# A two-layer attention and expert kernel: layer 2's values product ahead of the norm transposes, its second half projected ahead of the low-rank products, all expert masks on VectorE, part of the causal mask over 64 keys

## The chip, the cores and the metric

The kernel runs on one core of one Trainium2 chip. The metric is the time of one execution on the device, in microseconds (us). The core has five engines that run their own instruction streams and wait for each other by semaphores: TensorE (PE in the profile; PEld is its weight load), VectorE (DVE), ScalarE (ACT), GpSimd (POOL), and SyncE (SP), which issues most transfers. TensorE writes to eight PSUM banks, here PB0 to PB7; GpSimd works on SBUF alone.

## The reference

1,024 tokens (4 sequences of 256) of width 256 go through two layers, each an attention and an expert part with a layer norm in front and a residual around it. What matters here is layer 2:

```python
x = x + _L1_attn_ref(_layernorm(x), Wq, bq, Wk, bk, Wv, bv, Wo, bo)   # 16 heads, 4 groups, causal, then @ Wo + bo
x = x + _L1_ffn_ref(_layernorm(x), Wg, W1, W2, W3, A1, B1, A2, B2, A3, B3)

# _L1_ffn_ref: a dense gated network whose weights get a low-rank part of the expert that the router chose
logits = x @ Wg.T;  probs = softmax(logits);  rw, sel = top_k(probs, 2)
base1 = x @ W1.T;   base3 = x @ W3.T
a1_all = einsum('th,erh->ter', x, A1);  a3_all = einsum('th,erh->ter', x, A3)
for k in range(2):
    e = sel[:, k];  mask = one_hot(e, 8)
    x1 = base1 + einsum('ter,efr->tf', mask * a1_all[e], B1)
    x3 = base3 + einsum('ter,efr->tf', mask * a3_all[e], B3)
    x2 = silu(x1) * x3
    out += (x2 @ W2.T + low_rank(x2, A2, B2, mask)) * rw[:, k]
```

In both layers' attention a query sees only the keys up to its own position.

## The kernel before

The tokens lie as 8 tiles of 128; tiles 0 to 3 are half 0 and tiles 4 to 7 half 1, and an expert chunk c is half c (512 tokens, one PSUM bank wide). Precision is kept by splitting every float32 operand into a high and a low part: ScalarE copies the high part (`high`, L535), VectorE (L845) or GpSimd (L384) subtracts to get the low one, and each product is three matmuls (L1328 to L1330). The order of work on every engine is written out by hand; only semaphores tie the engines together.

**Attention.** `attention(l)` runs over n = 0 to 7; a step n treats two groups of heads of one sequence (two steps, st = 2n and 2n+1). TensorE makes scores once with the queries on the partitions, to find the maxima (`scores_late`, `scores_early`), and once with the keys on the partitions, for the exponentials. To the first kind a causal mask is added by matmul: the stationary operand `rotated` picks rows of `causal` and adds a large negative number above the diagonal. As these matmuls use 64 rows of the array, they go in pairs, slot 0 on rows 0 to 63 and slot 1 on rows 64 to 127; each slot needs two of them (c = 0 and 1, L1444 and L1463), one for the queries 0 to 63 and one for 64 to 127, and each writes all 128 keys of each head. VectorE takes the maxima (L903), ScalarE the exponentials (L630), GpSimd zeroes what lies above the diagonal (`causal_zeros`, L427, L441). `values(st)` multiplies by the values (L1532, L1535); `values_out` (L645) copies the product to SBUF, `values_to_tokens` (L1544) transposes it back, and `finish` (L931, L933) divides by the sums.

**The seam of layer 2.** The output projection of half 0 (`attended(0)`, `at_high`, `at_low`, `project(0)`) runs inside step n = 6, and its layer norm starts there: `ln_moments(0)` on VectorE (L851, L854), then `ln(3, (0,))` on GpSimd, the inverse standard deviation (`rstd`, L377, L380), then `ln_norm(3, 0)` on VectorE (L859). In step 7 TensorE transposes the normed half 0 (`to_features(3, 0)`, L1347) ahead of the last two values products. The function `ffn1` goes on with: router product of half 0 (`router(1, 0)`), first low-rank product `lora_down(0, 0)`, `router_to_tokens` (L1637), transposes of half 1 (`attended(1)`), second low-rank product `lora_down(0, 1)`, projection of half 1 (`project(1)`), the two base products of block 0 (`base`), then the masks' broadcast (`spread`, L1872 to L1878), the transposes of half 1's norm, and the first use of the masks (`first_lora`). VectorE follows the same order: the router's choice (`centred_logits` L1198 on, `choose1`), `add_projected(1)` (L885), moments, norm, masks.

**Masks.** For each chunk, the low-rank activations AH and AL are multiplied by the mask of the first choice (k = 0) and by the difference of the two masks (k = 1), for w = 0 (A1) and w = 1 (A3): 16 operations of 128x512. VectorE does the 8 of w = 0 (`lora_masked`, L1247), GpSimd the 8 of w = 1 (`masked_diff`, L516). After them GpSimd makes the low parts of the weight blocks (`w1_low`, L384).

**Expert loop.** 14 blocks (7 per chunk). In block `it`, TensorE runs `first_slot` (base and first-choice low rank into PB0 and PB1), `a2_second_and_down` of the block before, `second_slot` (adds the difference, L1812) and `a2_first`. ScalarE takes the silu of PB0 (L797), VectorE multiplies (XM, L1272), weighs (XK, L1278) and splits.

## Time and profile before

| what | us |
|---|---|
| median of 3 runs (748.64 to 751.05) | 749.58 |
| the profiled execution | 750.78 |
| its span, first to last instruction | 749.0 |
| TensorE busy in the span | 661.1 (88%) |
| VectorE, ScalarE, GpSimd busy | 387.1, 276.2, 228.5 |
| mean granted TensorE clock | 0.962 of full speed |

Stages by the trace: layer 1 attention to about 105 us, its shared experts to 210, its routed experts to 390, layer 2 attention to 491, the seam to about 555, the expert loop to the end. A row of the timeline begins with start and duration, then the engine, the line of the kernel, what was written and read, and how many instructions the row merges; in brackets stands how long the engine sat idle before it and what ended that. In a row of several instructions the duration reaches from the first start to the last end.

### The profile page before, as it was taken

To read this page: it belongs to the slowest core of one execution; us is meant where nothing else is said; L and a number is where in the kernel's file an instruction comes from. 1 tells how busy PE (TensorE), PEld (TensorE's weight loads), DVE (VectorE), ACT (ScalarE), POOL (GpSimd) and SP (SyncE) were. 2 spreads that over 40 slices of the span, in tenths; PEclk is the share of its full clock that TensorE was granted. 3 is DMA by queue.
4 is the path that set the end of the run, shared out by engine and by line. 5 is a ranking of instruction groups with operands and counts; after the bars stand their busy time and mean duration, and the time that the engine had idled before them with its cause. 6 is when DMAs were issued, how large, how long until landed. Compare 5 with 4: busy or idle time off the path is not lost.

```text
span 749.0 us, 10751 instructions
## 1 busy us (share of the span) xinstructions
PE 661.1 (88%) x3873; PEld 478.7 (64%) x3873; DVE 387.1 (52%) x844; ACT 276.2 (37%) x489; POOL 228.5 (31%) x257
## 2 busy tenths in 40 slices
PE   1999978999989999999946999966799999799994
PEld 1756645778756666666635666645578887588873
DVE  7555853753343333333326656738844446944444
ACT  3456544343311212111123566633553333133331
POOL 7023360167002121212253033633512321823210
PEclk9999999999999999999986999989899999999997
DMA  2600028573222221212144000100101211021100
GB/s 78 214 1 2 2 102 361 203 255 107 112 79 39 33 43 30 43 29 44 15 81 144 1 2 2 27 39 0 43 1 52 76 58 69 1 82 45 71 0 29
DMA packets 20595, 48.95 MB, mean 65 GB/s; under 512 B 2368, under 2 KB 13504, under 8 KB 20544
## 3 DMA queue, kind: packets, MB, share of 16 engines
q1 hardware_dynamic: 16464, 43.11, 16.7%
q0 software_dynamic: 4080, 5.15, 4.2%
q8 instruction: 33, 0.54, 0.3%
q14 instruction: 18, 0.15, 0.1%
HBM read 37.82 MB, written 10.43 MB: 64 GB/s over the span
## 4 chain that ended last, share of the span: by engine, by line
PE 76%; DVE 15%; ACT 3%; DMA 2%; issue 2%; POOL 1%; SPq 0%; DVEq 0%; ACTq 0%; POOLq 0%
PE PB L1717 11%; PE PB L1328 11%; PE PB L1330 10%; PE PB L1329 10%; PE PB L1767 7%; PE PB L1812 5%; PE PB L1725 3%; DVE XNP L859 2%; PE PB L1410 2%; PE PB L1532 2%; DVE MX L903 2%; PE PB L1760 2%; PE PB L1492 2%; PE PB L1411 1%; DVE MAl L1247 1%
## 5 line engine op out<-in xcount | busy, mean ns | idle before, releaser
L384 POOL TENSOR_TENSOR W1L<-W1R,W1H 128x1024 fp32r<-128x1024 f32 (+1 forms) x28 | 52.4, 1875 | 120.1 <-ACT W1H L535 120.1
L1717 PE MATMUL PB<-WE,XGT 128*128 x184 | 84.6, 603 | 0.4 <-issue 0.4
L491 POOL DMA_INDIRECT total<-RY,out_row x23 | 36.0, 1566 | 155.8 <-DVE RY L1187 155.8
L903 DVE TENSOR_REDUCE MX<-PB 128x2 f32<-128x512 f32 (+1 forms) x96 | 60.8, 684 | 37.6 <-PE PB L1463 24.6
L735 ACT ACTIVATE RHT<-PB 128x512 f32<-128x512 f32 x23 | 13.7, 597 | 142.0 <-PE PB L1760 142.0
L630 ACT ACTIVATE P<-PB 128x512 f32<-128x512 f32 x96 | 52.1, 595 | 24.2 <-PE PB L1495 20.0
L1767 PE MATMUL PB<-WE,RHT 128*128 x230 | 55.7, 389 | 0.8 <-ACT RHT L735 0.8
L1272 DVE TENSOR_TENSOR XM<-SK,PB 128x512 f32<-128x512 f32 x28 | 19.2, 686 | 71.8 <-PE PB L1330 38.0
L1717 PEld LDWEIGHTS PB<-WE,XGT 128*128 128x128 f32 x184 | 33.9, 193 | 34.9 <-issue 34.7
L535 ACT ACTIVATE XKh<-XK 128x512 fp32r<-128x512 f32 x42 | 26.6, 633 | 76.2 <-DVE XK L1278 74.9
L1347 PE MATMUL PB<-ident,XNP 128*128 128x128 f32 x80 | 16.0, 366 | 42.3 <-DVE XNP L859 42.3
L427 POOL TENSOR_SCALAR_AFFINE_SELECT P<-P 128x256 f32<-128x256 f32 x64 | 26.8, 421 | 77.5 <-ACT P L630 75.4
L1767 PEld LDWEIGHTS PB<-WE,RHT 128*128 128x128 f32 x230 | 41.8, 190 | 12.5 <-issue 7.7
L1347 PEld LDWEIGHTS PB<-ident,XNP 128*128 128x128 f32 x80 | 13.0, 191 | 44.1 <-DVE XNP L859 27.9
L1179 DVE COPY RHT<-PB 128x128 f32<-128x128 f32 x23 | 6.7, 292 | 65.1 <-PE PB L1760 65.1
L845 DVE TENSOR_TENSOR XKl<-XK,XKh 128x512 fp32r<-128x512 f32 x42 | 29.1, 693 | 12.8 <-ACT XKh L535 12.3
L1328 PE MATMUL PB<-XKh,W1H 128*128 128x512 f32 x84 | 33.1, 395 | 2.8 <-DVE XKl L845 1.6
L384 POOL TENSOR_TENSOR WL<-WR,WH 128x768 fp32r<-128x768 f32 x10 | 18.7, 1870 | 47.4 <-ACT WH L535 47.4
L1328 PE MATMUL PB<-XTh,WH 128*128 128x512 f32 x80 | 32.4, 406 | 0.5 <-ACT counts L700 0.5
L1330 PE MATMUL PB<-XKl,W1H 128*128 128x512 f32 x84 | 32.8, 391 | 0.0
L1329 PE MATMUL PB<-XKh,W1L 128*128 128x512 f32 x84 | 32.7, 389 | 0.0
L1329 PE MATMUL PB<-XTh,WL 128*128 128x512 f32 x80 | 31.9, 399 | 0.0
(273 smaller groups left out, 1623.3 us busy)
## 6 DMA issues: line engine op xcount, KB each, us to landing
WE<-in_we SPq DMA_DIRECT2D x16, 960.0 KB, 7.6
W1R<-in_w SPq DMA_DIRECT2D x14, 768.0 KB, 4.3
WR<-in_w SPq DMA_DIRECT2D x10, 384.0 KB, 3.5
slots<-empty SPq DMA_DIRECT2D x1, 2990.0 KB, 11.6
XG<-slots SPq DMA_DIRECT2D x23, 130.0 KB, 2.1
X<-in_x SPq DMA_DIRECT2D x4, 256.0 KB, 4.2
total<-X SPq DMA_DIRECT2D x1, 1024.0 KB, 4.7
X<-total SPq DMA_DIRECT2D x4, 256.0 KB, 3.4
```

The source lines that it names most:

```text
L384: g.tensor_tensor(dst, src, f32(hi), ALU.subtract).then_inc(sem(then), 1)
L491: g.indirect_dma_start(out=total0, out_offset=bass.IndirectOffsetOnAxis(ap=out_row[:, i % 4:i % 4 + 1], axis=0), in_=RY[:, i % 2, :], in_o ...
L630: a.activation(dst(slot), src, ACT.Exp, scale=D ** -0.5).then_inc(sem("exp"), 1)
L845: v.tensor_tensor(dst, src, f32(hi), ALU.subtract).then_inc(sem(then), 1)
L903: v.tensor_reduce(out_(slot), bank_view(PB[A_BANKS[(2 * unit + slot) % 4]][:]), axis=AX.X, op=ALU.max)\
L1328: mm(out_, wh, xh, start=start, stop=False)
L1329: mm(out_, wl, xh, start=False, stop=False)
L1330: return mm(out_, wh, xl, start=False, stop=stop)
L1347: last = nc.tensor.transpose(bank(kt)[:, tsl(t)], XN[:, 4 * h + t, tsl(kt)], ident[:])
L1717: last = mm(PB[3 * (j % 2) + n][:], XGT[:, j % 2, kt, :], cols_of(ev, kt * WGU + n * 512, 512), start=kt == 0, stop=kt == KT - 1)
L1767: last = mm(PB[7][:, 128:128 + H], RHT[:, i % 2, k, :], cols_of(before, KT * WGU + k * H, H), start=k == 0, stop=k == IT0 - 1)
L1812: last = mm(PB[w][:], a_, b_[:, w, 1, et, :], start=False, stop=(et == ET - 1 and b_ is MAl), skip_group_check=True)
```

## The change

1. `masked(...)` replaces both causal additions, in both layers: where the picked queries are 64 to 127 (`i != slot`), only keys 64 to 127 are written, half the columns.
2. In layer 2, `to_features(3, 0)` stands behind both last values products, with its ScalarE and VectorE parts (`xt_high`, `xt_low`) behind the last `values_out` and `finish`. GpSimd's `ln(3, (0,))` moves ahead of the zeroing of step 7.
3. In `ffn1`, `attended(1)` stands ahead of the router, and `project(1)` ahead of `lora_down(0, 1)`. Banks are renamed for it (`xt_bank`, `spread_bank`, the router's banks).
4. `masked_diff` is gone; VectorE does all 16 mask operations of a chunk, in four groups of four (k, w), and the last group of chunk 0 stands behind the first XM. One semaphore, `ma`, counts them.

The core of the diff:

```diff
 def causal_zeros(l):                                   # GpSimd
+                    if l == 1 and n == 7:
+                        ln(3, (0,))
                     on_all_queries(2 * n)
...
-            ln(3, (0,))
             ab_low(1)
             ln(3, (1,))
-            for c in range(NC):
-                masked_diff(c)
-                for it in range(c * FT1 + 1, (c + 1) * FT1 + 1):
-                    if it < NIT1:
-                        w1_low(it)
+            for it in range(1, NIT1):
+                w1_low(it)
...
-                if l == 1:                             # ScalarE
-                    xt_high(3, (0,))
                 values_out(B * G // 2 - 1)
...
+            xt_high(3, (0,))
+            at_high(1)
             router_logits(1, 0)
-            at_high(1)
             lora_high(0, (0,))
...
                         ln_norm(3, 0)                  # VectorE
-                        xt_low(3, (0,))
...
+            def lora_masked(c, k, w):
+                if k == 0 and w == 0:
+                    dve.wait_ge(sem("a_lo"), 4 * c + 4)
+                    if c:
+                        dve.wait_ge(sem("x3_mm"), 2 * FT1 * c)
+                dve.wait_ge(sem("spread_in"), 8 * c + (MASK_D if k else MASK_0))
+                for et in range(ET):
+                    m = MSK[:, et, 2 * k, 4 * c:4 * c + 4, :]
+                    for dst, src in ((MAh, AH), (MAl, AL)):
+                        v.tensor_tensor(dst[:, w, k, et, :], f32(src[:, w, et, :]), m, ALU.mult).then_inc(sem("ma"), 1)
+            xt_low(3, (0,))
             at_low(1)
             centred_logits(0)
...
             ln_norm(3, 1)
-            lora_masked(0)
+            lora_masked(0, 0, 0)
+            lora_masked(0, 0, 1)
             xt_low(3, (1,))
+            lora_masked(0, 1, 0)
...
                         v.tensor_tensor(XM[:, k, :], SK[:, k, :], PB[1][:], ALU.mult).then_inc(sem("x2m"), 1)
+                        if i == 0:
+                            lora_masked(0, 1, 1)
...
-                    lora_masked(1)
+                    lora_masked(1, 0, 0)
+                    lora_masked(1, 0, 1)
+                    down_output(0)
+                    lora_masked(1, 1, 0)
+                    lora_masked(1, 1, 1)
...
+                def masked(bank, slot, i, j, k0):      # TensorE
+                    r, first = rows_of[slot], 64 if i != slot else 0
+                    keys = bank[:].rearrange("p (j k) -> p j k", j=j)[:, :, k0 + first:k0 + 128]
+                    return mm(keys, rotated[r, i, :], causal[r, i, first:].unsqueeze(1).broadcast_to([64, j, 128 - first]),
+                              start=False, stop=(i == 1))
...
-                    if l == 1 and n == 7:
-                        to_features(3, 0)
                     values(2 * n)
                 values(B * G - 1)
+                if l == 1:
+                    to_features(3, 0)
                 values_to_tokens(B * G // 2 - 1)
...
-                        pe.wait_ge(sem("ma_pool" if w else "ma_dve"), 8 * c + 4)
+                        pe.wait_ge(sem("ma"), 16 * c + 4 * w + 4)
...
-                            pe.wait_ge(sem("ma_pool" if w else "ma_dve"), 8 * c + 8)
+                            pe.wait_ge(sem("ma"), 16 * c + 4 * w + 12)
...
+                pe.wait_ge(sem("x_att1"), 4)
+                attended(1)
                 router(1, 0)
                 pe.wait_ge(sem("exp"), 96)
                 lora_down(0, 0)
                 pe.wait_ge(sem("logits_T"), NC + 1)
-                pe.wait_ge(sem("x_att1"), 4)
-                router_to_tokens(1, PB[6], range(4))
-                attended(1)
+                router_to_tokens(1, PB[5], range(4))
+                project(1)
                 lora_down(0, 1)
-                project(1)
```

TensorE from the last scores of the attention to the router, before (NM and HOT are the last scores, P and VAP the values products, XNP the token rows that are transposed, OTS the values' way back, wrh the router):

```order
L1495 MATMUL PB<-NM,HOT 128x256 x4
L1347 MATMUL PB<-ident,XNP 128x128 x8
L1532 MATMUL PB<-P_64,VAP 17x256 x4
L1535 MATMUL PB<-P_54,VAP 17x128 x4
L1532 MATMUL PB<-P_64,VAP 17x256 x4
L1535 MATMUL PB<-P_54,VAP 17x128 x4
L1544 MATMUL PB<-ident,OTS 128x128 x4
L1328 MATMUL PB<-XTh,wrh 8x512
```

and the same place now:

```order
L1488 MATMUL PB<-NM,HOT 128x256 x4
L1525 MATMUL PB<-P_64,VAP 17x256 x4
L1528 MATMUL PB<-P_54,VAP 17x128 x4
L1525 MATMUL PB<-P_64,VAP 17x256 x4
L1528 MATMUL PB<-P_54,VAP 17x128 x4
L1335 MATMUL PB<-ident,XNP 128x128 x8
L1537 MATMUL PB<-ident,OTS 128x128 x4
L1335 MATMUL PB<-ident,XNP 128x128 x8
L1316 MATMUL PB<-XTh,wrh 8x512
```

The eight transposes of half 0 moved behind the values products, and those of half 1 (the second group of eight) moved in front of the router; before they stood behind it and behind `lora_down(0, 0)`.

VectorE from the norm of half 1 to the first weighing of chunk 0, before:

```order
L859 TENSOR_SCALAR XNP<-X,meanvar,rstd 128x256 x4
L1247 TENSOR_TENSOR MAh<-AH,MSK 128x512
L1247 TENSOR_TENSOR MAl<-AL,MSK 128x512
...
L1247 TENSOR_TENSOR MAl<-AL,MSK 128x512
L845 TENSOR_TENSOR XTl<-PB,XTh 128x512 x2
L1272 TENSOR_TENSOR XM<-SK,PB 128x512
L1278 TENSOR_TENSOR XK<-XM,RW 128x512
```

and now:

```order
L1227 TENSOR_TENSOR MAl<-AL,MSK 128x512
L828 TENSOR_TENSOR XTl<-PB,XTh 128x512 x2
L1227 TENSOR_TENSOR MAh<-AH,MSK 128x512
...
L1254 TENSOR_TENSOR XM<-SK,PB 128x512
L1227 TENSOR_TENSOR MAh<-AH,MSK 128x512
L1227 TENSOR_TENSOR MAl<-AL,MSK 128x512
L1227 TENSOR_TENSOR MAh<-AH,MSK 128x512
L1227 TENSOR_TENSOR MAl<-AL,MSK 128x512
L1262 TENSOR_TENSOR XK<-XM,RW 128x512
```

Eight mask operations stand between norm and XTl in both. New are four more between XTl and XM and four between XM and XK.

## Rows read from the trace of the kernel before

**Rows 1.** The page: the chain of work that ended last, by engine.

```profile
PE 76%; DVE 15%; ACT 3%; DMA 2%; issue 2%; POOL 1%; SPq 0%; DVEq 0%; ACTq 0%; POOLq 0%
```

**Rows 2.** Busy time by stretch: PE, PEld, DVE, ACT, POOL, granted clock, DMA share, GB/s.

```profile
497.00:500.00 3.00, 3.00 (x24) 2.12 (x28) 1.16 (x2) 1.19 (x2) 0.00 (x0) 0.50 0.00 0
...
541.00:629.00 88.00, 86.78 (x410) 71.35 (x410) 41.99 (x82) 38.61 (x60) 22.11 (x12) 1.00 0.13 45
```

**Rows 3.** Timeline: the end of layer 2's attention, all engines, by engine.

```profile
488.09 0.38 DVE L854 BATCH_NORM_AGGREGATE meanvar<-stats 128x2 f32<-128x6 f32 x4
490.25 0.42 DVE L933 TENSOR_TENSOR XNP<-PB,rden 128x256 f32<-128x256 f32 x1
493.99 2.86 DVE L859 TENSOR_SCALAR XNP<-X,meanvar,rstd 128x256 f32<-128x256 f32 x4 [3.31 <-POOL rstd L380]
...
491.74 0.89 POOL L427 TENSOR_SCALAR_AFFINE_SELECT P<-P 128x256 f32<-128x256 f32 x2 [0.58 <-ACT P L630]
...
492.91 1.04 POOL L380 TENSOR_TENSOR rstd<-vareps,mhalf 128x4 f32<-128x4 f32 x1
...
501.07 0.60 ACT L645 ACTIVATE OTS<-PB 128x512 f32<-128x512 f32 x1 [1.57 <-PE PB L1535]
...
496.90 1.97 PE L1347 MATMUL PB<-ident,XNP 128*128 128x128 f32 x8 [5.76 <-DVE XNP L859]
```

**Rows 4.** Timeline: from the router's logits to the addition of half 1's projection.

```profile
506.45 0.41 PE L1637 MATMUL PB<-ident,LT 8*128 8x8 f32 x4
...
509.32 0.18 DVE L1198 COPY logits<-PB 128x32 f32<-128x32 f32 x1
...
514.40 1.41 DVE L885 TENSOR_TENSOR X<-X,PB 128x256 f32<-128x256 f32 x4
```

**Rows 5.** Timeline of VectorE, then of GpSimd: half 1's norm and chunk 0's masks.

```profile
519.14 4.71 DVE L859 TENSOR_SCALAR XNP<-X,meanvar,rstd 128x256 f32<-128x256 f32 x4 [0.30 <-POOL rstd L380]
...
525.34 1.64 DVE L1247 TENSOR_TENSOR MAl<-AL,MSK 128x512 fp32r<-128x512 f32 x1
...
530.62 2.89 DVE L1247 TENSOR_TENSOR MAl<-AL,MSK 128x512 fp32r<-128x512 f32 x1
...
535.10 0.68 DVE L1247 TENSOR_TENSOR MAl<-AL,MSK 128x512 fp32r<-128x512 f32 x1
535.71 1.28 DVE L845 TENSOR_TENSOR XTl<-PB,XTh 128x512 fp32r<-128x512 f32 x2
...
524.83 1.60 POOL L516 TENSOR_TENSOR MAl<-AL,MSK 128x512 fp32r<-128x512 f32 x1
...
530.22 4.41 POOL L384 TENSOR_TENSOR W1L<-W1R,W1H 128x1024 fp32r<-128x1024 f32 x2 [0.67 <-ACT W1H L535]
```

**Rows 6.** Timeline: layer 2's first norm on VectorE, without GpSimd's large operations beside it.

```profile
396.59 1.35 DVE L859 TENSOR_SCALAR XNP<-X,meanvar,rstd 128x256 f32<-128x256 f32 x4
```

**Rows 7.** Timeline: ScalarE's table load; PE at a2_first(0) and at block 1's spread.

```profile
541.41 1.28 ACT L774 ACT_TABLE_LOAD   x1
...
543.76 0.39 PE L1328 MATMUL PB<-XKh,W1H 128*128 128x512 f32 x1
...
550.68 0.62 PE L1878 MATMUL PB<-rotated,PX 128*128 128x128 bf16 x8
```

**Rows 8.** Timeline: the border of the chunks; VectorE twice, then PE.

```profile
637.29 0.69 DVE L1247 TENSOR_TENSOR MAh<-AH,MSK 128x512 fp32r<-128x512 f32 x1
...
648.88 0.68 DVE L1272 TENSOR_TENSOR XM<-SK,PB 128x512 f32<-128x512 f32 x1
...
654.71 0.47 PE L1328 MATMUL PB<-XTh,W1H 128*128 128x512 f32 x1 [0.90 <-issue]
```

**Rows 9.** Timeline of PE: one early causal addition, its two pairs.

```profile
459.78 0.39 PE L1463 MATMUL PB<-causal,rotated 64*128 64x512 bf16 x2
...
460.01 0.38 PE L1463 MATMUL PB<-causal,rotated 64*128 64x512 bf16 x2
```

**Rows 10.** The page: VectorE's maxima, both forms; busy, mean ns, idle before, its releaser.

```profile
L903 DVE TENSOR_REDUCE MX<-PB 128x2 f32<-128x512 f32 (+1 forms) x96 | 60.8, 684 | 37.6 <-PE PB L1463 24.6
```

More of the change, by code:

```diff
@@ L234, in xt_bank @@
         def xt_bank(n, h, kt):
-            return PB[4 + kt if n == 3 else 6 + kt if n == 1 and h == 1 else KT * h + kt]
+            return PB[4 + 2 * h + kt if n == 3 else 6 + kt if n == 1 and h == 1 else KT * h + kt]
         SPREAD = [(c, what, k, et) for c in range(NC)
@@ L247, in spread_bank @@
         def spread_bank(n):
-            return PB[4 + n % 4 if n >= 8 else 6 + n % 2]
+            return PB[4 + n % 4 if n >= 8 else 4 + n % 2]
         def lora_bank(c, w, et):
@@ L552, in at_high @@
                     act.wait_ge(sem("at_T"), h * KT + kt + 1)
-                    high(XTh[:, kt, cols(h)], PB[4 + kt][:], "at_hi")
+                    high(XTh[:, kt, cols(h)], PB[4 + 2 * h + kt][:], "at_hi")
             def ab_high(half):
@@ L876, in at_low @@
                     dve.wait_ge(sem("at_hi"), h * KT + kt + 1)
-                    low(XTl[:, kt, cols(h)], PB[4 + kt][:], XTh[:, kt, cols(h)], "at_lo")
+                    low(XTl[:, kt, cols(h)], PB[4 + 2 * h + kt][:], XTh[:, kt, cols(h)], "at_lo")
             def add_projected(h):
@@ L883, in add_projected @@
                     dve.wait_ge(sem("x_bo"), t + 1)
-                    bank = PB[(4 if h else 6) + t // 2 % 2]
+                    bank = PB[6 + t // 2 % 2]
                     v.tensor_tensor(X[:, t, :], X[:, t, :], bank[:, (t % 2) * H:(t % 2) * H + H], ALU.add)\
@@ L1197, in centred_logits @@
                 dve.wait_ge(sem("logits1"), c + 1)
-                chain(v.tensor_copy(logits[:, ts, :], PB[4 if c else 6][:, 0:4 * E].rearrange("p (t e) -> p t e", t=4)))
+                chain(v.tensor_copy(logits[:, ts, :], PB[7 if c else 5][:, 0:4 * E].rearrange("p (t e) -> p t e", t=4)))
                 settle()
@@ L1233, in down_output @@
                 v.tensor_copy(DT1[:, 1, cols(c)], PB[7][:]).then_inc(sem("dt_dve1"), 1)
-            def lora_masked(c):
-                dve.wait_ge(sem("a_lo"), 4 * c + 4)
-                if c:
-                    dve.wait_ge(sem("x3_mm"), 2 * FT1 * c)
-                for w, k in ((0, 0), (0, 1)):
-                    if c and k:
-                        down_output(0)
-                    dve.wait_ge(sem("spread_in"), 8 * c + (MASK_D if k else MASK_0))
-                    for et in range(ET):
-                        m = MSK[:, et, 2 * k, 4 * c:4 * c + 4, :]
-                        for dst, src in ((MAh, AH), (MAl, AL)):
-                            v.tensor_tensor(dst[:, w, k, et, :], f32(src[:, w, et, :]), m, ALU.mult)\
-                             .then_inc(sem("ma_dve"), 1)
+            def lora_masked(c, k, w):
[9 more added lines that the diff above has]
+            xt_low(3, (0,))
             at_low(1)
@@ L1443, in scores_late @@
                         for slot, r in enumerate(rows_of):
-                            last = mm(banks[slot][:].rearrange("p (j k) -> p j k", j=2)[:, :, 128:256], rotated[r, c, :],
-                                      causal[r, c, :].unsqueeze(1).broadcast_to([64, 2, 128]), start=False, stop=(c == 1))
+                            last = masked(banks[slot], slot, c, 2, 128)
                             if c:
@@ L1462, in scores_early @@
                         for slot, r in enumerate(rows_of):
-                            last = mm(banks[slot][:].rearrange("p (j k) -> p j k", j=4), rotated[r, c, :],
-                                      causal[r, c, :].unsqueeze(1).broadcast_to([64, 4, 128]), start=False, stop=(c == 1))
+                            last = masked(banks[slot], slot, c, 4, 0)
                             if c:
@@ L1607, in attended @@
                 pe.wait_ge(sem("att"), 8 * 1 + 4 * h + 4)
-                transpose_half(h, lambda kt: PB[4 + kt], "at_T")
+                transpose_half(h, lambda kt: PB[4 + 2 * h + kt], "at_T")
             def project(h):
@@ L1617, in project @@
                 for t in range(4 * h, 4 * h + 4):
-                    o = PB[(4 if h else 6) + t // 2 % 2][:, (t % 2) * H:(t % 2) * H + H]
+                    o = PB[6 + t // 2 % 2][:, (t % 2) * H:(t % 2) * H + H]
                     for kt in range(KT):
@@ L1918, in ffn1 @@
                 pe.wait_ge(sem("logits_T"), NC + 2)
-                router_to_tokens(1, PB[4], range(4, 8))
+                router_to_tokens(1, PB[7], range(4, 8))
                 for c in range(NC):
```

18 lines of the change are left out of this document (3 added, 15 removed).

## The prediction

> **What bounds the kernel now.** I read the chain of work that ended last first: it is TensorE for three quarters of the span and VectorE for 15% [rows 1]. So a stage is worth what TensorE idles in it. Next the busy time by stretch: in the expert loop TensorE works 86.78 of 88 us at the full clock [rows 2]; nothing on the other engines matters there. What is left is the seam between layer 2's attention and that loop, and the border of the two chunks, so I read those in the timeline. Three things are to be seen. TensorE waits 5.76 us for the norm of half 0, though two values products that need none of it stand behind the transposes; the norm is late because its inverse deviation, whose statistics were done at 488.5, stands on GpSimd behind the last zeroing [rows 3]. TensorE comes back at half clock: 0.50 from 497 to 500, and eight transposes take 1.97 [rows 2, 3]. And VectorE goes slowly where GpSimd runs a large operation beside it: a norm of four tiles takes 4.71 us in the seam and 1.35 elsewhere; a mask operation takes 1.64 beside GpSimd's mask and 0.68 alone; one beside the weights' low part takes 2.89 [rows 5, 6]. VectorE is then the engine for which all wait.
>
> **The sum: the seam.** Times of the profiled execution; what is not named keeps its duration.
>
> *Norm of half 0.* The inverse deviation now follows the statistics at once: one small operation and one of 1.04 [rows 3], ready at 489.8. VectorE is free at 490.7 (490.25 and 0.42 [rows 3]). The four norm operations cost 1.35 alone, 2.86 beside GpSimd [rows 3, 6]; the zeroing runs beside them, so I take 2.3: done at 493.0, not 496.85. The moved step makes the zeroing late: it ended at 492.6 [rows 3], now at about 493.2.
>
> *TensorE up to the way back.* Both values products took 2.2 us at half clock (from the transposes' end at 498.87 to ScalarE's copy at 501.07 [rows 3]), so some 0.8 for the second after the zeroing at full clock: 494.1. Transposes of half 0: half of 1.97, done at 495.1. The way back (`values_to_tokens`) then starts at 495.1; before, one copy of 0.60 after 501.07 [rows 3], so at 501.7. **6.6 us earlier.**
>
> *Router.* Before, it followed the way back without a wait. Now it waits for `finish` (0.7) and for half 0's low part behind it on VectorE (1.28 [rows 5]), with half 1's transposes beside that: 2.2 us given back. Its transposed logits, at 506.45 before [rows 4], come at 502.05, ready at 502.5. But VectorE read them only at 509.32, since the low part of half 1's transposes stood in front, and these stood on TensorE behind the low-rank product [rows 4]. Now that part is over by 499.5. VectorE goes on at 502.5: **6.8 us earlier.**
>
> *Choice, addition, statistics.* The same operations, so the norm of half 1 starts 6.8 before 519.14 [rows 5], at 512.3. The projection that the addition needs now has 24 matmuls of 256 columns behind the logits; at half of 0.231 each (thirty of 512 columns lie between 543.76 and 550.68 [rows 7]) it ends at 505.3, and VectorE adds at 507.6 (514.40 less 6.8 [rows 4]). Hidden with 2.3 us to spare. The low-rank product and the base products behind it end at 510.9, also ahead of need.
>
> *Norm of half 1 and first masks.* With no GpSimd mask beside it the norm takes 1.35, not 4.71 [rows 5, 6]: 513.7. Eight masks at 0.61 each (535.10 to 535.71 [rows 5]): 518.6. Two low parts of XT: 519.8. Before that point was 536.9 (535.71 and two steps).
>
> *Second masks.* Eight more, where VectorE had none: 4.9 us that are new on the path. GpSimd's first weight block starts near 519 and collides with the first four; its pair of operations took 4.41 and held one mask for 2.89 [rows 5]. I charge 2.7 for it (bounds 0, if it comes elsewhere, and 3.7, both operations waited out). Four masks end at 525.0, XM at 525.7, four more at 528.1, then XK, its high and low part: `a2_first(0)` at 530.2 against 543.76 [rows 7].
>
> *Block 1.* Its base needs the silu of the second choice. ScalarE must first do the router's exponential of half 1, with a table load of 1.28 [rows 7] on either side, some 3.4 us after XK's high part at 529.6: 533.0. TensorE waits 1.4 us there, which it did not before. Then 24 matmuls at 0.231: the spread starts at 538.6 against 550.68 [rows 7]. From there TensorE is the bound in both kernels. **12.1 us gained**, less 0.5 for a stretch at half clock, since TensorE is idle in small pieces from 512 to 533: **11.6**.
>
> **The sum: the border.** VectorE starts masks at 637.29 and reaches XM at 648.88 [rows 8]; it did 8 masks slowed by GpSimd's 8 and one copy. Now 16 masks and the copy, 17 steps of 0.61, 10.4: XM at 647.7, 1.2 earlier. TensorE's first low-rank product waits only until 639.8, so it also keeps its clock, but the second slot waits for VectorE anyway. After it TensorE waits for the low part of the next weights until 654.71 [rows 8], a chain that starts with XK; with XK's own 0.2 us of waiting gone this gives **1.4**.
>
> **The sum: the causal part.** Half of the additions get half as long. An early one runs as two pairs, the second 0.23 after the first, about what 512 columns take alone [rows 9]: a pair costs its longer member. In the new shape pair one is (long, short) and pair two (short, long). If they keep their order, the last ends as before, and only slot 0 is ready sooner, by half of 0.21 in an early and of 0.11 in a late addition. VectorE waits 24.6 us for the early ones in 13 places [rows 10], but these waits lie on the path in few of them. Floor 0, ceiling 13 times 0.1; I take **0.5** for both layers.
>
> The Trainium skill, "TensorE: Matmul & The Clock Gate", section "The mechanism", says that matmuls start and end strictly in program order; by it the last of the four can't end sooner and the term is between 0 and the 0.5. "TensorEngine Tiling (Array Packing)", section "Key Properties", says that tiles run independently; by it slot 1 would run ahead, which is the third rival. Rows 9 fit both.
>
> Together 11.6 + 1.4 + 0.5 = 13.5 us. The profiled execution took 750.78, of which 1.8 lie outside the span; its span would be 735.5. Against the median of 749.58, 1.2 below it, **736.1 us**.
>
> **The rivals.**
>
> *1. The clock stays low in the seam (chance 0.2).* TensorE's work from 512 to 533 is broken by waits for VectorE and ScalarE. For it: after 5.76 us idle it got 0.50 for 3 us [rows 2, 3]. Against: the waits are each under 2.5 us. A stretch of 3 us at half clock costs 1.5 us where TensorE is the bound; two, one of them in block 1, cost 3, and half clock in the attention's tail puts 1.5 in front of VectorE's chain. 736.1 + 4 = 740.
>
> *2. GpSimd's low parts and zeroing miss VectorE, or ScalarE runs ahead (0.12).* Then the 2.7 and part of the first norm's 0.9 come back: about 732.8.
>
> *3. The slots run independently in the causal part (0.1).* Then each addition ends after three quarters of its time: 0.107 off each of 8 early and 0.053 off each of 16 late ones, 1.7 a layer, 3.4 in all where TensorE is the bound. 736.1 less 2.9: 733.2.
>
> *4. The seam gains, but a wait I do not see gives back half (0.12).* The place would be block 1: the spread of chunk 1's masks needs VectorE's choice, which needs ScalarE's exponential, which needs the statistics behind eight more masks. I put it at 534.2 for a spread at 538.6, 4.4 us of cover. If the eight masks there ran at 1.56, it would be 7.6 later and the spread 3.2 late; with the collision's upper bound 742.
>
> *5. Slower: VectorE is too slow for 16 masks (0.02).* If a mask costs 1.56 by its own nature (two operands in SBUF, one of them bf16) and not by GpSimd's company, 16 masks cost 15.2 us more in each chunk than I count: 736.1 + 30.4 = 766.5. It decides from 1.03 us per mask on (13.5 divided by 32 is 0.42 above 0.61). Against it stand the mask at 535.10, 0.68 us long with GpSimd done, and the one at 637.29, which started at 0.69 before GpSimd's [rows 5, 8].
>
> *6. The moves do nothing (0.02).* VectorE's chain from the logits on was bound by something that no row shows, so the 6.8 us don't come and only the masks' and the norm's part stays: 742.9.
>
> My own case has the rest, 0.42, with 734 to 738.5 around it.
>
> **How the numbers follow.** The upper end takes in rivals 1 and 4, the lower end 2 and 3 and half of their sum: **731.5 to 742.5**. About 0.3% (2.2 us) is what a measurement of this kernel can tell from no change. Faster by more than that: all but rival 5 and what is like it, 0.96; within it 0.02; slower 0.02.
>
> **What would show it.** Right: no idle of TensorE near 5 us at 491; values products ahead of the transposes; logits read by VectorE near 502.5; half 1's norm about 1.4 long; masks in steps of 0.61 except where the low parts of W1 run; the spread of block 1 near 538.6; XM of chunk 1 about 10.4 after its first mask. Wrong: masks over 1 us with GpSimd idle, TensorE waiting in block 1 for the spread's inputs, a causal addition whose second pair starts sooner than 0.2 us after the first, or a granted clock at 0.5 behind 530.

## The result, and the profile after

The changed kernel took **730.07 us** in the median of 4 runs (728.63 to 731.6), against 749.58 before: ratio 0.9738, 95% interval 0.9707 to 0.977, a gain of 19.5 us where 13.5 was forecast. The profiled execution took 731.6 us, its span is 729.4. Two later series of the same kernel, each beside its own runs of the kernel before, gave 0.9779 (0.976 to 0.9798) and 0.9752 (0.9725 to 0.9778): gains of 16.8 and 18.2 us. So the first series is the largest of three, and part of its surplus is chance: the range's low end of 731.5 stands for a gain of 18.1, and the second series alone would have lain inside it.

The page begins:

```profile
span 729.4 us, 10749 instructions
## 1 busy us (share of the span) xinstructions
PE 653.3 (90%) x3873; PEld 474.2 (65%) x3873; DVE 380.9 (52%) x860; ACT 276.3 (38%) x489; POOL 205.5 (28%) x241
```

TensorE and VectorE work 8 and 6 us less than before. GpSimd has 16 mask operations fewer.

To see where 19.6 us of span went, I cut both traces at the same instructions, TensorE's each time (in brackets where each begins before and now):

| stage | before | after | gain |
|---|---|---|---|
| to the first norm transposes | 17.11 | 17.35 | -0.24 |
| attention, layer 1 (17.11; 17.35) | 88.44 | 87.13 | 1.31 |
| shared block, to the first routed matmul (105.55; 104.48) | 101.54 | 100.35 | 1.19 |
| routed experts (207.09; 204.83) | 195.01 | 194.46 | 0.55 |
| attention, layer 2, to the way back of step 6 (402.10; 399.29) | 87.17 | 85.96 | 1.21 |
| to the way back of step 7 (489.27; 485.25) | 12.45 | 5.20 | 7.25 |
| seam, to the spread in block 1 (501.72; 490.45) | 48.96 | 42.91 | 6.05 |
| expert loop to the end (550.68; 533.36) | 198.32 | 196.04 | 2.28 |

First the end of layer 2's attention in the timeline of the changed kernel; it answers to [rows 3, 4]. L842 is the norm, L380 the inverse deviation, L1335 the transposes, L1537 the way back, L1180 VectorE's read of the logits.

```profile
484.86 1.04 POOL L380 TENSOR_TENSOR rstd<-vareps,mhalf 128x4 f32<-128x4 f32 x1
486.58 2.26 DVE L842 TENSOR_SCALAR XNP<-X,meanvar,rstd 128x256 f32<-128x256 f32 x4
...
489.52 1.09 PE L1335 MATMUL PB<-ident,XNP 128*128 128x128 f32 x8
489.66 0.60 ACT L630 ACTIVATE OTS<-PB 128x512 f32<-128x512 f32 x1 [1.52 <-PE PB L1528]
...
490.45 0.60 PE L1537 MATMUL PB<-ident,OTS 128*128 128x128 f32 x4
...
497.84 0.19 DVE L1180 COPY logits<-PB 128x32 f32<-128x32 f32 x1 [3.31 <-PE PB L1630]
```

The 5.76 us of idle are gone; the eight transposes take 1.09 at full clock instead of 1.97, and the norm is done ahead of them. VectorE reads the logits 12.6 us after the way back of step 6; before it was 20.05 (489.27 to 509.32).

The masks, in the same timeline (L1227 the masks, L1254 XM, L1262 XK), which answer to [rows 5, 7]:

```profile
507.66 1.38 DVE L842 TENSOR_SCALAR XNP<-X,meanvar,rstd 128x256 f32<-128x256 f32 x4 [0.31 <-POOL rstd L380]
...
508.96 0.69 DVE L1227 TENSOR_TENSOR MAh<-AH,MSK 128x512 fp32r<-128x512 f32 x1
...
509.56 0.69 DVE L1227 TENSOR_TENSOR MAl<-AL,MSK 128x512 fp32r<-128x512 f32 x1
...
513.17 0.68 DVE L1227 TENSOR_TENSOR MAl<-AL,MSK 128x512 fp32r<-128x512 f32 x1
513.70 4.10 POOL L384 TENSOR_TENSOR W1L<-W1R,W1H 128x1024 fp32r<-128x1024 f32 x2 [6.08 <-ACT W1H L520]
...
514.97 1.69 DVE L1227 TENSOR_TENSOR MAh<-AH,MSK 128x512 fp32r<-128x512 f32 x1
516.59 1.76 DVE L1227 TENSOR_TENSOR MAl<-AL,MSK 128x512 fp32r<-128x512 f32 x1
518.27 0.68 DVE L1227 TENSOR_TENSOR MAh<-AH,MSK 128x512 fp32r<-128x512 f32 x1
...
519.48 0.68 DVE L1254 TENSOR_TENSOR XM<-SK,PB 128x512 f32<-128x512 f32 x1
...
522.48 0.68 DVE L1262 TENSOR_TENSOR XK<-XM,RW 128x512 f32<-128x512 f32 x1
...
526.67 0.60 ACT L780 ACTIVATE SK<-PB 128x512 f32<-128x512 f32 x1
533.36 0.62 PE L1871 MATMUL PB<-rotated,PX 128*128 128x128 bf16 x8
```

The masks come every 0.60 us, except the two that lie beside GpSimd's low part of the weights, 1.69 and 1.76. TensorE's clock, by stretch (busy time of each engine, then the granted clock):

```profile
497.00:500.00 3.00, 3.00 (x26) 2.62 (x26) 2.04 (x7) 0.83 (x2) 0.00 (x0) 1.00 0.00 0
...
520.00:524.00 4.00, 3.02 (x9) 1.99 (x8) 3.78 (x10) 0.79 (x2) 0.00 (x0) 0.59 0.31 131
524.00:527.00 3.00, 3.00 (x8) 2.32 (x8) 2.01 (x16) 2.96 (x4) 0.00 (x0) 0.50 0.00 0
527.00:530.00 3.00, 3.00 (x13) 2.36 (x13) 2.83 (x12) 1.33 (x2) 0.00 (x0) 0.91 0.00 0
```

The half clock behind the attention [rows 2] is gone; one stretch of it comes at 520.7, behind a wait of 1.64 us for the masks, and ends at about 527.5.

### The profile page after: what moved, and what is told of

It reads as the page before. It is cut to its first block and busy times, and to the rows that moved or that the text cites. A ratio compares the mean times of both kernels' runs of the same rounds, so it can differ in the third digit from the quotient of the medians.

```text
span 729.4 us, 10749 instructions
## 1 busy us (share of the span) xinstructions
PE 653.3 (90%) x3873; PEld 474.2 (65%) x3873; DVE 380.9 (52%) x860; ACT 276.3 (38%) x489; POOL 205.5 (28%) x241
## 5 line engine op out<-in xcount | busy, mean ns | idle before, releaser
L1254 DVE TENSOR_TENSOR XM<-SK,PB 128x512 f32<-128x512 f32 x28 | 19.2, 686 | 72.1 <-PE PB L1318 38.3
L1335 PE MATMUL PB<-ident,XNP 128*128 128x128 f32 x80 | 14.3, 337 | 32.5 <-DVE XNP L842 31.6
L1335 PEld LDWEIGHTS PB<-ident,XNP 128*128 128x128 f32 x80 | 11.5, 174 | 34.8 <-DVE XNP L842 22.1
L1318 PE MATMUL PB<-XTl,WH 128*128 128x512 f32 x80 | 31.4, 392 | 0.0
```

The source lines that it names most:

```text
L1318: return mm(out_, wh, xl, start=False, stop=stop)
```

## The experiments

The stages are those of the table above, with attention 2 counted to the way back of step 7. The ratio is to the kernel before, run on the same chip. The kernels of a group between blank rows shared one chip.

| kernel | median | ratio, interval | att. 1 | att. 2 | seam | rest |
|---|---|---|---|---|---|---|
| causal part alone | 747.18 | 0.9972 (0.995 to 0.9994) | 87.06 | 102.01 | 48.97 | 198.64 |
| all but the causal part | 734.42 | 0.9789 (0.9768 to 0.9811) | 88.41 | 92.66 | 42.82 | 196.07 |
| masks alone | 741.81 | 0.9904 (0.9885 to 0.9923) | 88.70 | 99.00 | 43.36 | 195.93 |
| all but the masks | 737.85 | 0.9853 (0.9828 to 0.9879) | 86.44 | 91.47 | 49.87 | 198.60 |
| | | | | | | |
| changed, again | 731.22 | 0.9779 (0.976 to 0.9798) | 87.32 | 91.17 | 42.85 | 196.02 |
| equal pairs | 730.88 | 0.9773 (0.9759 to 0.9788) | 87.49 | 90.27 | 42.61 | 197.10 |
| late projection | 735.23 | 0.9828 (0.9808 to 0.9848) | 87.27 | 91.42 | 47.14 | 197.05 |
| block 8 early | 730.85 | 0.9782 (0.9758 to 0.9805) | 86.63 | 90.20 | 42.61 | 194.92 |
| | | | | | | |
| changed, third | 730.2 | 0.9752 (0.9725 to 0.9778) | 86.96 | 90.25 | 42.59 | 197.04 |
| inverse deviation late | 736.9 | 0.9838 (0.9805 to 0.9871) | 86.35 | 94.36 | 45.40 | 197.04 |
| transposes first | 734.06 | 0.9798 (0.9772 to 0.9825) | 87.06 | 93.93 | 42.37 | 196.13 |

**The causal part, alone and taken out.** In the kernel before, both additions call the new function:

```diff
+                def masked(bank, slot, i, j, k0):
+                    r, first = rows_of[slot], 64 if i != slot else 0
+                    keys = bank[:].rearrange("p (j k) -> p j k", j=j)[:, :, k0 + first:k0 + 128]
+                    return mm(keys, rotated[r, i, :], causal[r, i, first:].unsqueeze(1).broadcast_to([64, j, 128 - first]),
+                              start=False, stop=(i == 1))
```

> The kernel before with one part of the change, the causal additions over 64 keys, in both layers. Theory: the two slots run independently on their halves of the array, so each addition ends after three quarters of its old time; in the changed kernel's trace both attentions together are 2.3 us shorter (1.1 and 1.2). Expected 747.3 us, an early addition's group 0.50 us long instead of 0.60. Rival A, a pair costs its longer member: 749.1, group unchanged at 0.60. Rival B, all of the 4.0 us by which the changed kernel is ahead at step 6 of layer 2's attention belongs to this part: 745.6.

And in the changed kernel all keys are written again:

```diff
-                    r, first = rows_of[slot], 64 if i != slot else 0
+                    r, first = rows_of[slot], 0
```

> The changed kernel with the causal additions over all 128 keys again. Theory: 2.3 us slower than the changed kernel's 730.1, so 732.4. Rival A (a pair costs its longer member): 730.6. Rival B (4.0 us belong to this part): 734.1. If the clock's fall that the trace before shows at 111 to 114.5 us comes and goes by itself, it may stand in either of these profiles.

Alone it gains 2.1 us by the medians (749.29 beside it; the interval allows 0.4 to 3.7). Its own trace does not show it in layer 2: attention 2 took 102.01 where that of before took 99.62. TensorE had a stretch at half clock there that no other trace has (0.53 from 427.5 to 434.7), and the idle of 5.76 us at the norm was still there. Taken out, the part costs 1.3 us in the first attention and 1.5 in the second, against 0.5 forecast for both. The median of 734.42 is more than that, and closer to the 734.1 of rival B than to the 732.4 that I expected; but no changed kernel ran beside it, and as shares of the kernel before the difference is 0.8 to 3.8 us, by which of the three series is taken.

Part of these stage differences is not the causal part but the clock. Layer 2's attention begins at half clock in every trace, for longer in some than in others, so its stages must be compared at the same granted clock. The first 8 us of it, in all but the causal part and in the third series of the changed kernel:

```profile
401.85:409.85 8.00, 8.00 (x32) 6.70 (x33) 5.05 (x8) 3.75 (x7) 0.00 (x0) 0.79 0.03 11
```

```profile
397.42:405.42 8.00, 8.00 (x32) 6.66 (x33) 5.02 (x8) 3.72 (x7) 0.00 (x0) 0.79 0.00 0
```

From there to the way back of step 6 the first took 86.01 and the second 85.06: 0.95 for the causal part in layer 2. The rest of the 1.5 lies in step 7, where all but the causal part ran at 0.57 from 490 to 494. In layer 1 the three traces without the part took 88.41 to 88.70, the ten with it 86.35 to 87.49: 1.5 in the mean, with a scatter of 1.1 in the ten. So the part is worth from 2.1 us (its median alone) to 2.5 (0.95 and 1.5).

Why it is more than 0.5 is seen in an early addition, first before, then in the changed kernel; the last two rows are the same four matmuls in a window that ends at 456.165, and in one that ends at 456.24.

```profile
459.78 0.60 PE L1463 MATMUL PB<-causal,rotated 64*128 64x512 bf16 x4
```

```profile
456.04 0.50 PE L1411 MATMUL PB<-causal,rotated 64*128 64x512 bf16 x4
...
456.04 0.39 PE L1411 MATMUL PB<-causal,rotated 64*128 64x512 bf16 x2
...
456.04 0.50 PE L1411 MATMUL PB<-causal,rotated 64*128 64x512 bf16 x3
```

The third to start does so 0.13 after the first, the fourth 0.23 after it. By "a pair costs its longer member" both would start 0.23 after it [rows 9], and the four would still take 0.60. They take 0.50. Which one is third, its size tells. These were running on TensorE between 456.17 and 456.20, behind the start of the third and ahead of that of the fourth:

```profile
L1411 PE MATMUL PB<-causal,rotated 64*128 64x512 bf16 x2 | 0.5, 384 | 0.0
L1411 PE MATMUL PB<-causal,rotated 64*128 64x256 bf16 x1 | 0.3, 284 | 0.0
```

Two of 512 columns are under way and one of 256. So the third is the long one of slot 1, which is issued last: it starts while slot 0 is still in its own long one. A late addition takes 0.34 instead of 0.39. With 8 early and 16 late ones in each layer that is 8 x 0.10 + 16 x 0.05 = 1.6 us a layer, where rival 3 had 1.7. In the stages 1.3 to 1.5 of it arrive in layer 1 and 0.95 in layer 2.

**Equal pairs.** If pairs counted, this kernel would be the faster one: slot 1's two matmuls change places, so that the long ones go together and the short ones too.

```diff
-                            last = masked(banks[slot], slot, c, 2, 128)
+                            last = masked(banks[slot], slot, c ^ slot, 2, 128, c)
...
-                            last = masked(banks[slot], slot, c, 4, 0)
+                            last = masked(banks[slot], slot, c ^ slot, 4, 0, c)
```

> The changed kernel with slot 1 taking its two causal matmuls in the other order, so that the two of a pair are equally long: both slots full, then both half. Theory (slots run independently, each takes full plus half in any order): layer 1's attention 87.1 us as in the changed kernel, total within 0.5 of it. Rival A (a pair costs its longer member, and the changed kernel's gain is only slot 0's earlier release): a further 0.11 us for each early and 0.05 for each late addition on the path, 1 to 3 us faster in all.

It is the same: 730.88 against 731.22, and from the start of layer 2's attention to the way back of step 6 it took 85.08, at the 0.79 at which the third series took 85.06. Its early additions take 0.50 too, with the second pair at least 0.22 behind the first (the first row is a window that ends at 454.3):

```profile
454.08 0.39 PE L1411 MATMUL PB<-causal,rotated 64*128 64x512 bf16 x2
...
454.08 0.50 PE L1411 MATMUL PB<-causal,rotated 64*128 64x512 bf16 x4
```

So the order within a group doesn't matter, only the sum of columns in each half of the rows. The Trainium skill, "TensorEngine Tiling (Array Packing)", section "Key Properties", says that tiles operate independently; by it the trace agrees. The Trainium skill, "TensorE: Matmul & The Clock Gate", section "The mechanism", says that matmuls are in program order in start and end. By it the trace does not agree: the long one of slot 1, issued last, starts 0.13 us after the first, and the short one of slot 0 that is issued ahead of it 0.23 after it. The measured 0.50 decides against the 0 to 0.5 us that I drew from it.

**The masks, alone and taken out.** Masks alone is the kernel before with part 4 of the change. All but the masks is the changed kernel with this put back:

```diff
             ln(3, (1,))
-            for it in range(1, NIT1):
-                w1_low(it)
+            for c in range(NC):
+                masked_diff(c)
+                for it in range(c * FT1 + 1, (c + 1) * FT1 + 1):
+                    if it < NIT1:
+                        w1_low(it)
...
             lora_masked(0, 0, 0)
-            lora_masked(0, 0, 1)
-            xt_low(3, (1,))
             lora_masked(0, 1, 0)
+            xt_low(3, (1,))
```

> The kernel before with only the masks moved: all 16 operations of a chunk on VectorE in the new places; order of the seam as before. Theory: half 1's norm falls from 4.7 to 1.4 us and the masks come in steps of 0.60, VectorE reaches the first a2 product of block 0 7.5 us sooner, of which block 1's silu takes back 1.3; at the border 1.5 more. Expected 749.6 less 7.7: 741.9. Rival: VectorE is too slow for 16 masks, each costs 1.56: 766. Rival: the masks are hidden without the moves, and this alone gives only the border's 1.5: 748.

> The changed kernel with the masks of w = 1 on GpSimd again, as before; the moves and the causal part stay. Theory: the moves give 6.8 to 8 us and the causal part 2.3, of the order of 739.5; the norm of half 1 is 4.7 long again and masks take 1.56 beside GpSimd. Rival: the moves and the masks overlap in what they gain, so that this is nearly as fast as the changed kernel, 733 or less.

Alone the masks give 7.5 us (749.29 to 741.81), 5.6 in the seam and 2.4 behind it; taken out they cost 7.0 and 2.6 there, with a median of 737.85 where I expected 739.5 (6.6 to 7.8 us above the three of the changed kernel). The 7.5 alone is as forecast (7.7), and it settles rival 5: a mask takes 0.60 without GpSimd's company. At the border 1.5 was forecast and 2.4 and 2.6 found; about 1.0 of that is the clock at the very end (below). All but the masks shows both prices side by side, VectorE first, then GpSimd, at the same time:

```profile
504.76 3.56 DVE L859 TENSOR_SCALAR XNP<-X,meanvar,rstd 128x256 f32<-128x256 f32 x3
508.25 1.64 DVE L1244 TENSOR_TENSOR MAh<-AH,MSK 128x512 fp32r<-128x512 f32 x1
...
516.07 2.86 DVE L1244 TENSOR_TENSOR MAl<-AL,MSK 128x512 fp32r<-128x512 f32 x1
```

```profile
504.62 1.24 POOL L518 TENSOR_TENSOR MAh<-AH,MSK 128x512 fp32r<-128x512 f32 x1 [0.22 <-ACT MSK L768]
...
509.30 1.60 POOL L518 TENSOR_TENSOR MAh<-AH,MSK 128x512 fp32r<-128x512 f32 x1
...
515.54 4.51 POOL L384 TENSOR_TENSOR W1L<-W1R,W1H 128x1024 fp32r<-128x1024 f32 x2
```

Together the two engines finish two masks in 1.56 us; VectorE alone does two in 1.2. And the norm of half 1, beside GpSimd's first masks, takes more than 3.56 us here (that row holds three of its four operations) where it takes 1.38 without them.

**The moves, one at a time.** The first series leaves 7.4 us for parts 2 and 3 together (masks alone 741.81, all but causal 734.42). Three kernels put one move back each in the changed kernel. *Late projection*: half 1 is transposed behind the router and the first low-rank product, and projected behind the second, as before; ScalarE's copies follow that order.

```diff
-                pe.wait_ge(sem("x_att1"), 4)
-                attended(1)
                 router(1, 0)
                 pe.wait_ge(sem("exp"), 96)
                 lora_down(0, 0)
                 pe.wait_ge(sem("logits_T"), NC + 1)
+                pe.wait_ge(sem("x_att1"), 4)
                 router_to_tokens(1, PB[5], range(4))
-                project(1)
+                attended(1)
                 lora_down(0, 1)
+                project(1)
```

> The changed kernel with half 1's transposes and projection back behind the router and the low-rank products, as before; the values product stays ahead of half 0's transposes. Theory, by the trace of the changed kernel: the router starts some 0.5 us sooner, the transposes come behind the first low-rank product, and VectorE reads the logits 0.7 to 1.5 us later than 497.84; so 1 us slower than the changed kernel, 731. Then nearly all that the moves give comes from the values product and the earlier inverse deviation. Rival: half the moves' gain comes from here, 734.

My expectation fell: it costs 4.0 us. In its timeline VectorE waits long, and reads the logits at 502.09 where the changed kernel of the same series reads them at 497.52:

```profile
491.98 1.28 DVE L828 TENSOR_TENSOR XTl<-PB,XTh 128x512 fp32r<-128x512 f32 x2
500.88 1.29 DVE L828 TENSOR_TENSOR XTl<-PB,XTh 128x512 fp32r<-128x512 f32 x2 [7.62 <-ACT XTh L520]
502.09 0.18 DVE L1180 COPY logits<-PB 128x32 f32<-128x32 f32 x1
```

The low part of half 1 stands ahead of the logits on VectorE, so its transposes decide when the logits are read, wherever the projection itself lies. That is the step that the prediction had named for the 6.8 us, and that I had lost sight of here. But 1.6 of the 4.0 us is the clock. Without half 1's transposes TensorE idles 2.10 us ahead of the router, and then it ran at 0.51 from 494 to 497.5, where the changed kernel has 1.00:

```profile
494.00:497.50 3.50, 3.50 (x10) 2.24 (x8) 0.00 (x0) 0.59 (x1) 0.00 (x0) 0.51 0.02 5
```

So the transposed logits come 8.51 us behind the way back of step 7 and not 6.94.

*Inverse deviation late* puts GpSimd's step behind the zeroing again, *transposes first* puts the transposes of half 0 ahead of both values products, with their high and low parts where these were:

```diff
-                    if l == 1 and n == 7:
-                        ln(3, (0,))
                     on_all_queries(2 * n)
...
             causal_zeros(1)
+            ln(3, (0,))
             ab_low(1)
```

> The changed kernel with one step put back: GpSimd's inverse deviation for the norm of half 0 stands behind the last zeroing again, the values products stay ahead of the transposes. My theory: in the changed kernel the inverse deviation is ready at 485.9 and the zeroing ends at 488.7, with the norm done at 488.8. Here the inverse deviation comes at 490.0, the norm at 492.4, the transposes at 493.1 and the way back behind them some 2.6 us later; all behind it on VectorE shifts by that. 733.8 us, with the last OTS transposes 2.6 us later after the ones before them than in the changed kernel (5.2 there), the stages behind as before. Rival: the zeroing gets 1.3 us earlier and the values with it, and the way back could be bound by them alone: 732.2. Rival: the idle of TensorE near 4 us brings half clock for the router and the projection behind: 735.5.

```diff
+                    if l == 1 and n == 7:
+                        to_features(3, 0)
                     values(2 * n)
                 values(B * G - 1)
-                if l == 1:
-                    to_features(3, 0)
```

> The changed kernel with the other step put back: the transposes of half 0's norm stand ahead of the last two values products (with their high part ahead of the values' copy and their low part behind the norm), the early inverse deviation stays. My theory: the norm is done at 488.8, the values products need the zeroing at 488.7 anyway; transposes to 489.9, the two products behind them to 491.9, copy, way back at 492.5 against 490.45: 2.0 us later, of which the low part that is then done early gives nothing back, since the router waits for half 1's transposes: 733.2 us. Rival: the order is worth nothing once the norm is early (the first product fits in the wait that is there anyway, the low part is done earlier): 731.2. Rival: most of the 4 us that the late projection's run left unexplained lie here: 735.

They cost 6.7 and 3.9 us against 730.2, where I expected 2.6 and 2.0 (733.8 and 733.2 against 731.2); for the late deviation the nearest of my values was that of the half clock, 735.5. From the way back of step 6 to that of step 7 the changed kernel takes 5.2 us, these two 9.4 and 8.2: 4.2 and 3.0 more (2.6 and 2.0 were forecast), together just the 7.2 that lie between it and the kernel before (12.45). So each half of part 2 has its share there, and neither hides the other; but each share holds some us at half clock, as that of the kernel before does. The rest of the late deviation's price is the clock. TensorE, by stretch, and its first operations behind the wait:

```profile
488.00:491.00 3.00, 0.84 (x16) 0.37 (x16) 1.52 (x1) 0.60 (x1) 2.92 (x4) 1.00 0.03 5
491.00:494.00 3.00, 1.60 (x8) 1.60 (x9) 1.34 (x4) 0.45 (x1) 0.23 (x1) 0.59 0.00 0
494.00:497.00 3.00, 2.10 (x10) 1.73 (x9) 1.71 (x4) 0.75 (x2) 0.00 (x0) 0.50 0.00 0
497.00:500.00 3.00, 3.00 (x11) 1.44 (x11) 1.55 (x3) 1.19 (x2) 0.00 (x0) 0.50 0.00 0
```

```profile
492.40 1.97 PE L1334 MATMUL PB<-ident,XNP 128*128 128x128 f32 x8 [3.38 <-DVE XNP L841]
```

TensorE comes back from an idle of 3.38 us at half clock and keeps it till about 501.8; the seam is 2.8 us longer (45.40 against 42.59). With the transposes first the wait ahead of them is 1.77 and the same eight take 1.11. But the clock falls right behind them, while the values products run, and is back for the seam, which is as short as in the changed kernel (42.37):

```profile
489.00:491.00 2.00, 2.00 (x28) 1.21 (x28) 1.00 (x2) 1.08 (x2) 1.29 (x1) 0.65 0.00 0
491.00:493.00 2.00, 1.48 (x20) 0.49 (x12) 0.29 (x1) 0.45 (x1) 0.00 (x0) 0.50 0.00 0
```

The three prices add up to 14.6 us, twice the 7.4 that parts 2 and 3 are worth together. Each was measured with the other moves in place, and each kernel has a stretch at half clock at 489 to 502 that the changed kernel lacks. I take this clock for a main cause of the excess, but how two moves put back at once do was not run.

**Block 8 early.** One try for more: at the border, TensorE waits 0.90 us for the low part of the next weights (that row stands below). ScalarE now makes their high part ahead of the border.

```diff
-                        if k and 2 <= it + 1 < NIT1:
+                        if k and 2 <= it + 1 < NIT1 and it != FT1:
                             w1_high(it + 1, 0)
...
                     lora_high(1, (0,))
+                    w1_high(FT1 + 1, 0)
```

> The changed kernel with ScalarE making the high part of block 8's first weights before the border of the chunks, at the changed kernel's 611 us, instead of inside block 7; GpSimd's low part follows at once, while VectorE works from PSUM. Theory: TensorE's wait of 0.90 us at 635 for that low part goes, and VectorE's operation beside it falls from 1.28 to 0.69: 0.9 to 1.3 us faster than the changed kernel, 729. Rival: the low part collides with VectorE's adds of A2m and the border starts later by what is gained: no difference.

The wait is gone and the last stage is 1.1 us shorter in the profile (194.92 against 196.02, with the same granted clock of 0.88 in the last 16 us), but the medians, 730.85 and 731.22, can't be told apart: its five runs lie between 725.9 and 733.96. It stays open whether it gains.

**The changed kernel again.** Its two repeats are the measure of what identical code does.

> The changed kernel once more, on the chip of the following runs. Theory: of the 19.6 us between the two profiled executions, 1.2 in layer 1's shared experts are a stretch of TensorE at half clock that comes and goes by itself (three of six profiles have it: before, before with nothing but the masks lacks it); so the median over more runs is 730 to 731, and the profile's stages are 87.1 for layer 1's attention, 91.2 for layer 2's, 42.9 for the seam behind it. Rival: the stages move by over 1 us, and the ledger of the change can't be kept by stages.

In thirteen traces the shared block took 100.3 to 100.4 us in nine and 101.2 to 101.6 in four (before, all but causal, equal pairs, late deviation), none of which changed it; of the six traces that I had when I wrote the lines above it is two, and not three. The extra time is one stretch at low clock, in the trace of before:

```profile
111.00:115.00 4.00, 4.00 (x12) 3.12 (x11) 1.71 (x8) 0.00 (x0) 1.27 (x2) 0.57 1.01 424
```

```profile
111.00:115.00 4.00, 3.06 (x17) 2.14 (x15) 1.88 (x5) 1.13 (x3) 0.71 (x1) 1.00 1.02 428
```

The first is before, the second the changed kernel. The routed experts took from 192.4 to 195.0, and again the clock parts them: eight traces have 0.91 from 205 to 225 us and took 194.0 to 195.0, five have 1.00 and took 192.4 to 192.8. The expert loop is parted by the clock of its last 16 us. In turn before, the changed kernel, and its third series:

```profile
733.00:749.00 16.00, 7.10 (x24) 5.00 (x22) 7.18 (x13) 1.86 (x3) 0.00 (x0) 0.69 0.09 34
```

```profile
713.40:729.40 16.00, 7.08 (x27) 5.06 (x25) 7.17 (x13) 1.86 (x3) 0.00 (x0) 0.88 0.09 34
```

```profile
711.30:727.30 16.00, 7.08 (x23) 4.79 (x21) 7.18 (x13) 1.86 (x3) 0.00 (x0) 0.72 0.09 34
```

The same code took 196.04 in the second and 197.04 in the third. In the table above, the kernels with all masks on VectorE took 195.93 to 196.13 in that stage at 0.88 or 0.89 (194.92 with block 8 early) and 197.04 to 197.10 at 0.70 to 0.73; those with masks on GpSimd took 198.32 to 198.64, all at 0.69 or 0.70. So of the 2.4 and 2.6 us above, about 1.0 is this clock and 1.3 to 1.6 the border. What decides the length of the slow stretch is not shown.

## Where the prediction held and where it failed

Faster was right, and the size was not: 13.5 us forecast, 19.5 measured in this series, 1.4 us beyond the low end of the range. By steps, in the profiled pair:

- *Norm of half 0*: 2.3 forecast, 2.26 taken. The way back came 7.25 us earlier in relation to step 6, forecast 6.6; 0.5 of the difference is the zeroing, which I had put 0.6 late for the moved step. It ended 3.44 behind the way back of step 6 (488.69 less 485.25), before 3.36 (492.63 less 489.27).
- *Router, logits*: 6.8 forecast, 7.45 found (20.05 less 12.6): the same 0.6, carried on. The 2.2 given back at the router came as told, and both late waits of the changed kernel at the seam, the projection and the low-rank product, stayed hidden.
- *Norm of half 1*: 1.35 and 1.38. *Masks*: 0.61 and 0.60 a step.
- *Collision*: 2.7 charged; the two masks took from 514.97 to 518.27, 3.30 instead of 1.2, so 2.1.
- *Block 1*: "TensorE waits 1.4 us there" failed. The second silu ended at 527.3, 1.7 us sooner than I put it (measured from the way back of step 6), and TensorE had no wait in block 1: at half clock until 527.5 it was still in `a2_first(0)` when the silu ended. The 0.5 charged for that clock was right. The seam in all: 11.6 forecast, 7.25 + 6.05 = **13.3** found, a term mis-sized by 1.7: 0.6 from the zeroing and what is ahead of the logits, 0.6 from the collision, the rest from steps that I had rounded up.
- *Border*: 1.4 forecast. From the first mask (619.96) to XM (630.20) it took 10.24, forecast 10.4; TensorE's wait for the low part, a row that answers to [rows 8], shows the gain since the spread of block 1: 102.48 against 104.03 (654.71 less 550.68), so **1.55**.

```profile
635.84 0.47 PE L1316 MATMUL PB<-XTh,W1H 128*128 128x512 f32 x1 [0.90 <-issue]
```

- *Causal part*: this is the step that failed. I wrote that "a pair costs its longer member" and took 0.5, with a ceiling of 1.3. The profiled pair shows 1.31 + 1.21 = **2.5**, the part alone 2.1 by its median, the part taken out 2.8 by its stages; where layer 2 is compared at an equal clock it is 2.1 to 2.5. Rival 3, the slots that run independently, is what happens; it had a chance of 0.1. [Rows 9] fit both readings, as the text itself said, and no row tipped the scale: with matmuls of equal length the two can't be told apart. The ceiling was wrong too, for it counted only VectorE's waits and not TensorE's own time, 1.6 us a layer.
- *What no step held*: 1.19 in the shared block and 0.55 in the routed experts are differences of unchanged code, 1.7 us, most of it a stretch at low clock in the trace of before. Some 0.7 more lies in the tail (2.28 less 1.55 of the border), where the granted clock of the last 16 us was 0.69 before and 0.88 in the changed kernel; two traces of the changed kernel differ there by 1.0.

Sum of surpluses: seam 1.7, causal 2.0, border 0.1, unchanged code 1.7, tail 0.7, less 0.2 at the start: 6.0, which takes 13.5 to 19.5. The range missed for two reasons: its low end took in rivals 2 and 3 only in part (both in full are 736.1 - 3.3 - 2.9 = 729.9), and it left nothing for what unchanged stages do from one run to the next. "Half of their sum" is 3.1 and gives 733.0, so the 731.5 is not what its own wording gives. The repeats, 731.22 and 730.2, lie 0.3 and 1.3 us below it, but the kernel before was faster beside them too: their gains of 16.8 and 18.2 stand on either side of the 18.1 that 731.5 means. With 2.1 to 2.5 in place of the 0.5 for the causal part the forecast would have been 734.5 to 734.1.

Of the rivals, 1 (the clock stays low) came in the mild form that had been charged, 2 in part (0.6 of the collision), 4, 5 and 6 not at all.

## What to carry to other kernels

Where two forms of a cost fit the rows because all operands are equally long, give both a real chance: the change that makes them unequal is what will tell. Where an in-order engine has a step ahead of the critical one (here the low part ahead of the logits), the matmuls that feed that step set the time; move them first. Before a range is closed, compare stages that the change does not touch, in two runs if there are two: what they scatter by belongs in it. And when two traces are compared stage by stage, put the granted clock of each stage beside its time: here it accounts for 1 to 2 us in stages whose code is the same.

## What the runs showed of the hardware that I had not expected

Two chains of matmuls on separate halves of the array's rows don't wait for each other pair by pair: with 512 and 256 columns in one half and 256 and 512 in the other, the four take 0.50 us, and so they do with 512 and 256 in both, where four with 512 take 0.60. In the first of these orders the long matmul that is issued last starts ahead of the short one issued before it.

An idle of TensorE of 3.38 us brought its clock down to half, and it came back 9.4 us after the idle ended, a time in which TensorE was idle in part. But no such idle is needed. With the transposes first the clock fell behind a wait of 1.77, in the midst of work (0.65 from 489 to 491, with TensorE busy for 1.23 of the 3 us ahead of that). In all but the causal part it fell near 490.5, within a wait of 0.88, with TensorE busy for 2.70 of the 3 us up to 490. And in the changed kernel it fell at 520.7, behind a wait of 1.64, in a stretch in which TensorE was busy for about half the time (2.15 of 4 us from 516 to 520). So the length of the last wait alone doesn't tell what comes.
